# A graph attention layer: the factor exp(0.01 r) moved into A's rows, one-hot selection of r, other cast and halving choices, unread matmuls

## The chip, the cores and the metric

One core of a Trainium2 chip. The metric is the device time in microseconds of one execution of the program. PE is the matmul engine (TensorE), ACT the ScalarE, DVE the VectorE, POOL the GpSimd, SP the engine that issues plain DMAs.

## The reference

x is 2048 x 128, adj 2048 x 2048 (f32, all entries stored), W 128 x 128, a 1 x 256.

```python
XW = X @ W
s_col = XW @ a[0, :f]
s_row = XW @ a[0, f:]
Z1 = leaky_relu(s_row[:, None] + s_col[None, :], negative_slope=0.01)
den = exp(Z1)
num = A @ den
att = where(num != 0, den / where(num != 0, num, 1.0), 0.0)
H = A @ (att @ XW)
out = _layernorm(x + H)          # over the last axis
```

## The kernel before

Write r for s_row and c for s_col. den(i, j) is exp of leaky_relu(r_i + c_j), so it is a plain product exp(r_i) exp(c_j) where r_i + c_j is positive and exp(0.01 r_i) exp(0.01 c_j) where it is negative. The kernel sorts the nodes by r and by c. In sorted order the border between the two branches is a staircase: a block of 128 columns J (sorted by c) has only a few blocks of 128 rows k that hold both branches. Those mixed blocks are computed as true exponents, 31 at most ("slots"), and multiplied on PE; all others go through sums of A's rows weighted with the exponents.

Stages, in order of time:

1. r, c and XW from x and W (L316, f32 matmuls of 512 columns, two records per matmul); ranks of r by comparison on DVE, of c by groups; `place_sorted` (L358) turns ranks into gather indices, perm_r and perm_c, and brings r and c in sorted order (rs, cs).
2. The rows of adj-transposed are gathered in the order of r by POOL's indirect DMAs (`fetch`, L277) in two halves of columns, h = 0 and 1, 16 blocks of 128 x 1024 f32 each. Each block is split in two f16 parts in `A`: the high part (a cast; ACT at L518 for the first half, DVE at L823 for the second) and the residual (DVE, `low_part` at L196). A gathered block of the second half lands in the space of a block of the first half that has its residual.
3. Meanwhile DVE finds the staircase (`staircase`, `staircase_slots`): the row range of each column block and, by a one-hot product over 31 x 16 (the last three operations of `staircase_slots`), the r of each slot (`rslot`). PE spreads c to all partitions (L375, 16 f32 matmuls of 128 columns, semaphore crow_t), ACT copies it to `crow` (L523), and builds the slots' z = r + c (`den_logs`, L538), DVE the leaky_relu of z (L803), ACT its exponent (`den_exps`, L545 and L546, as f16 and as f32), DVE its second f16 part (L809), all in `D`. `weights` (L510, L513) and `weights_low` make the exponents of c (`wgt`); `E` holds the exponents of r, laid out for PE: `add_sums` (L387, L389) multiplies them with each block of A, and `split_sums` takes the results to `sums`.
4. The main loop, 32 tiles t: h = t // 16, J = t % 16, each a 128 x 1024 tile of num. PE: `add_num` (L417, the mixed blocks in a loop at L423, L427), two tiles later `add_bt` (L438, f32: BT += XW_J^T times att), and during the first half `add_sums` of the second half's blocks by the table SUMS_AT. ACT per tile: Square (L588), Ln (L590), Relu of r + c (L570), Exp (L597). DVE: the subtraction (L870) and the product with num (L876). ACT's further work (weights, logs, exps of slot groups 1 to 5) and DVE's casts and residuals (`high_part`, AHEAD = 3 before the loop, then one per tile) are spread over the first 14 tiles by tables. att leaves out the factor exp(0.01 r), which is put into BT at the end (`e01`, made by ACT in tiles 12 and 13; L882 and L898 multiply).
5. BT is turned back (L444), split in two f16 parts (ACT L615, DVE L901) and scattered in node order to DRAM by 16 indirect DMAs of POOL (L296), eight after the first half, eight at the end; SP loads it (L223, `D<-d_b`).
6. H by 192 matmuls (L470) in four quarters of 512 rows, transposed back (L303), added to x, layernorm on DVE (L909 to L919) with a square root on ACT, out by SP.

The order on each engine is the order in which the program is written; nothing reorders it. A queue that waits for a semaphore holds everything written behind it. The one-hot selection in question is written so:

```python
link(V.tensor_tensor(s3, steps[:, 1, :]..., ramp[:, 0:NB]..., ALU.is_equal))
link(V.tensor_tensor(s3, s3, rs[:, :]..., ALU.mult))
V.tensor_reduce(rslot[:, :], s3, AX.X, ALU.add).then_inc(S["slots_ready"], 1)
```

## Time and profile before

| what | value |
|---|---|
| median of 3 runs (lowest, highest) | 340.24 us (340.2, 342.59) |
| profiled execution: its own time | 339.67 us |
| its span, first to last instruction | 337.9 us |
| busy share: PE, ACT, DVE, POOL | 80%, 64%, 59%, 26% |
| first tile's first matmul (t = 0) | 88.48 us |
| second half's first matmul (t = 16) | 182.41 us |
| second row of scatters begins | 271.01 us |
| last product begins | 284.99 us |

The trace is of one execution, 339.67 us by the clock that measures the runs; its span lies inside that. Times in the trace count from the span's first instruction. PE's share is a mean over stages that differ: in some it is always busy, in others it waits for casts, gathers or signals of other engines. The granted clock of PE is 1.00 or 0.50 at a given moment (2.4 or 1.2 GHz); a figure between is the mean of a stretch that has both.

### The profile page before, as it was taken

What the parts mean: (1) busy time and instruction counts of PE and PEld (TensorE: products, weight loads), DVE (VectorE), ACT (ScalarE), POOL (GpSimd) and SP (SyncE); (2) the same over time, 40 slices, a digit from 0 to 9 for tenths busy, and PEclk for the clock granted to TensorE, in tenths of its full rate; (3) what the DMA queues carried; (4) which work ended last, traced back from release to release, by engine and by line L of the source; (5) the groups of instructions that cost most, each with busy time, mean ns of one, the idle gap of its engine ahead of it and who ended that gap; (6) DMA issues with size and microseconds to landing.
All of it is one profiled execution on the core that took longest, in us unless ns stands there. A gap on an engine that the chain in (4) does not pass through costs nothing.

```text
span 337.9 us, 4174 instructions
## 1 busy us (share of the span) xinstructions
PE 270.9 (80%) x1245; PEld 134.1 (40%) x1245; DVE 198.6 (59%) x332; ACT 214.9 (64%) x261; POOL 88.4 (26%) x92
## 2 busy tenths in 40 slices
PE   3792546964787999999998999999999602999991
PEld 2491335421233444444443444444444201444440
DVE  0679899887868869868856563655445510021333
ACT  2396266499589989899889896998889300020101
POOL 5501477788788200000000000470000072000000
PEclk9955557778599999999999999999999965899997
DMA  5001599766566300000000000010000054001111
GB/s 155 0 2 50 158 352 395 256 190 170 180 198 176 116 2 0 1 2 0 0 0 2 0 0 2 19 44 0 2 0 1 2 163 146 1 0 33 31 31 31
DMA packets 13905, 24.60 MB, mean 73 GB/s; under 512 B 1728, under 2 KB 8256, under 8 KB 13888
## 3 DMA queue, kind: packets, MB, share of 16 engines
q0 software_dynamic: 5632, 18.88, 17.1%
q1 hardware_dynamic: 8256, 5.50, 5.7%
q8 instruction: 10, 0.16, 0.2%
q14 instruction: 7, 0.06, 0.1%
HBM read 21.23 MB, written 3.15 MB: 72 GB/s over the span
## 4 chain that ended last, share of the span: by engine, by line
PE 46%; ACT 15%; DVE 12%; issue 7%; POOL 4%; DMA 3%; another core or an unknown queue 1%; ACTq 1%; POOLq 0%; DVEq 0%
PE ps L423 16%; PE ps L470 13%; PE ps L438 9%; DVE stage L870 4%; ACT stage L590 3%; POOL A L277 2%; ACT stage L597 2%; ACT stage L588 2%; ACT A L518 2%; DMA A<-adjT,perm 2%; DVE A L196 2%; POOL d_b L296 2%; DVE stage L876 2%; PE ps L387 2%; PE ps L417 2%
## 5 line engine op out<-in xcount | busy, mean ns | idle before, releaser
L423 PE MATMUL ps<-A,D 128*128 x372 | 87.0, 383 | 0.7 <-issue 0.2
L438 PE MATMUL ps<-stage,xws 128*128 128x512 f32 x128 | 60.4, 594 | 3.5 <-DVE stage L876 3.5
L870 DVE TENSOR_TENSOR stage<-tmp,stage 128x1024 f32<-128x1024 f32 x32 | 39.2, 1225 | 37.0 <-ACT stage L590 32.0
L296 POOL DMA_INDIRECT d_b<-crow,ranku x16 | 18.1, 1132 | 150.2 <-DVE crow L886 102.2
L470 PE MATMUL ps<-A,D 128*128 128x512 f16 x192 | 44.3, 393 | 14.7 <-DMA D<-d_b 14.7
L876 DVE SCALAR_TENSOR_TENSOR stage<-ps,stage 128x1024 f32<-128x1024 f32 x32 | 39.2, 1224 | 24.4 <-ACT stage L597 23.6
L423 PEld LDWEIGHTS ps<-A,D 128*128 x372 | 36.4, 98 | 40.7 <-issue 10.5
L597 ACT ACTIVATE stage<-stage,ebias 128x1024 f32<-128x1024 f32 x32 | 36.8, 1150 | 12.6 <-DVE stage L870 12.6
L277 POOL DMA_INDIRECT A<-adjT,perm x31 | 36.2, 1166 | 18.3 <-issue 9.4
L588 ACT ACTIVATE stage<-ps 128x1024 f32<-128x1024 f32 x32 | 32.5, 1017 | 7.9 <-PE ps L427 7.6
L590 ACT ACTIVATE stage<-stage,epst 128x1024 f32<-128x1024 f32 x32 | 36.8, 1150 | 1.1
L196 DVE TENSOR_TENSOR A<-A 128x1024 f16<-128x1024 f32 x31 | 36.8, 1220 | 0.2
L387 PE MATMUL ps<-A,E 128*128 128x512 f16 x64 | 27.9, 436 | 10.6 <-DVE A L196 10.5
L570 ACT ACTIVATE tmp<-rrow,c 128x1024 f32<-128x1024 f32 x32 | 36.4, 1137 | 0.0
L470 PEld LDWEIGHTS ps<-A,D 128*128 128x128 f16 x192 | 19.2, 101 | 38.4 <-DMA D<-d_b 15.0
L438 PEld LDWEIGHTS ps<-stage,xws 128*128 128x128 f32 x128 | 22.8, 190 | 22.1 <-issue 15.3
L909 DVE TENSOR_TENSOR crow<-stage,ps 128x512 f32<-128x512 f32 x4 | 2.7, 687 | 48.8 <-PE ps L303 48.8
L621 ACT COPY rrow<-ps 128x512 f32<-128x512 f32 x4 | 2.3, 586 | 41.1 <-PE ps L470 41.1
L389 PE MATMUL ps<-A,E 128*96 128x512 f16 x64 | 27.7, 433 | 0.0
L289 POOL DMA_INDIRECT xws<-d_xw,perm x16 | 22.6, 1412 | 4.9 <-issue 4.9
L518 ACT CAST A<-A 128x1024 f16<-128x1024 f32 x16 | 16.4, 1047 | 4.8 <-DMA A<-adjT,perm 3.3
L417 PE MATMUL ps<-sums,wgt 128*128 128x256 f16 x64 | 12.5, 278 | 7.6 <-DVE stage L876 3.7
(167 smaller groups left out, 275.0 us busy)
## 6 DMA issues: line engine op xcount, KB each, us to landing
tmp<-xT SPq DMA_DIRECT2D x4, 256.0 KB, 4.1
d_xw<-stage SPq DMA_DIRECT2D x1, 1024.0 KB, 5.1
D<-d_b SPq DMA_DIRECT2D x4, 256.0 KB, 3.7
out<-crow SPq DMA_DIRECT2D x4, 256.0 KB, 2.3
A<-adjT,perm POOLq DMA_INDIRECT x31, 5.4
xws<-d_xw,perm POOLq DMA_INDIRECT x16
d_b<-crow,ranku POOLq DMA_INDIRECT x16
stage<-wT SPq DMA_DIRECT2D x1, 64.0 KB, 1.8
```

The source lines that it names most:

```text
L196: return engine.tensor_tensor(A[:, h, b, 1, :], raw[n], A[:, h, b, 0, :], ALU.subtract)
L277: nc.gpsimd.indirect_dma_start(out=raw[n], out_offset=None, in_=rows, in_offset=bass.IndirectOffsetOnAxis(ap=perm[:, 0, h, b:b + 1], axis= ...
L387: nc.tensor.matmul(ps[0:R, bank, :], E[:, b, :], A[:, h, b, 0, c * W:(c + 1) * W], start=(b == 0), stop=False, skip_group_check=True)
L423: nc.tensor.matmul(num[bank + c], D[:, d, bass.ds(slot, 1), :], A[:, h, bass.ds(k, 1), a, c * W:(c + 1) * W], start=False, stop=False, ski ...
L438: nc.tensor.matmul(bt[2 * h + c], xws[:, J * FEAT:(J + 1) * FEAT], L_t[t % LRING][:, c * W:(c + 1) * W], start=(J == 0), stop=(J == NB - 1 ...
L470: mm = nc.tensor.matmul(bt[c], B16[:, k, d, :], A[:, c // 2, k, a, c % 2 * W:(c % 2 + 1) * W], start=(k == 0 and i == 0), stop=(k == NB - ...
L570: nc.scalar.activation(lz[t % 2], rrow[:, h * H:(h + 1) * H], ACT.Relu, bias=c99[:, J:J + 1], scale=1.0 - SLOPE).then_inc(S["lz_ready"], 1)
L588: nc.scalar.activation(L, num2[t % 2], ACT.Square, scale=1.0 / 256).then_inc(S["sq_done"], 1)
L590: nc.scalar.activation(L, L, ACT.Ln, bias=epst[:, 1:2]).then_inc(S["ln_done"], 1)
L597: nc.scalar.activation(L, L, ACT.Exp, bias=ebias[:, J:J + 1]).then_inc(S["exp_done"], 1)
L870: V.tensor_tensor(L, lz[t % 2], L, ALU.subtract).then_inc(S["sub_done"], 1)
L876: V.scalar_tensor_tensor(L, num2[t % 2], 1.0 / 256, L, ALU.mult, ALU.mult).then_inc(S["att_ready"], 1)
```

## The change

- **exp(0.01 r) in A's rows.** The cast to the high part takes a scale per partition (`ecol`), the residual becomes one `scalar_tensor_tensor` (raw times ecol minus the high part). Then all exponents are taken relative to it: `den_logs` is a Relu itself, with scale 0.99, so DVE's leaky_relu operations go; three activations for E in place of six (the others are ones, set once by three memsets of POOL); the e01 activations and the multiplication of BT go (BT is copied, c = 2 by DVE, c = 3 by ACT); ebias goes.
- **One-hot r per slot.** One 16 x 31 comparison on DVE, a transpose of rs on PE, a scaled copy on ACT, a small matmul (L435 of the changed kernel) and a copy of 128 x 31 by DVE (`slot_values`, after two residuals).
- **Casts.** Blocks 14 and 15 of the first half are cast by DVE (OWN_CASTS = 2). In the second half one block is cast per tile (CAST_AT), one block ahead of its use; SUMS_AT follows. Weights, logs and exps of the first groups come one tile later; sums of the second half are split after Ln and after the subtraction of tile 14; the transposes of the first BT half come one tile later.
- **Last row block** (J = 15 of h = 1) as two items of 512 columns (ITEMS, 33 in all); the chain of c = 2 goes ahead of that of c = 3.
- **H's last quarter** in two halves (PARTS): 96 matmuls of 256 columns, and copies, layernorm and output by halves.
- **Unread matmuls** (`keep_warm`, 128 x 512, into a bank that is overwritten later): 4 and 5 at the start, 10 ahead of and 4 behind the second `place_sorted`, 4 behind each `add_sums` of first-half blocks 11 to 15, and 18 ahead of the last product, which wait for the first 14 scatters (the last two have a semaphore of their own, b_late).

```diff
-AHEAD = 3
+IDLE_FROM = 11
+OWN_CASTS = 2
+CAST_AT = ((1,), (2,), (3,), (4, 5), (6,), (7, 8), (9,), (10, 11), (12,), (13,), (14,), (15,))
-SUMS_AT = tuple((0,) if t == 0 else (1, 2) if t == 1 else (t,) if 3 <= t < 13 else (13, 14) if t == 13 else (15,) if t == 14 else () for t in range(NB))
+SUMS_AT = ((0,), (), (1,), (2,), (3,), (4, 5), (6,), (7, 8), (9,), (10, 11), (12,), (13,), (14,), (15,), (), ())
+PARTS = ((0, 4), (4, 4), (8, 4), (12, 2), (14, 2))
...
-            return engine.tensor_tensor(A[:, h, b, 1, :], raw[n], A[:, h, b, 0, :], ALU.subtract)
+            return engine.scalar_tensor_tensor(A[:, h, b, 1, :], raw[n], ecol[:, b:b + 1], A[:, h, b, 0, :], ALU.mult, ALU.subtract)
...
+            def keep_warm(count, bank):
+                for _ in range(count):
+                    nc.tensor.matmul(ps[:, bank, :], sums[:, 0:P], sums[:, 0:W], start=True, stop=True)
...
+            pe.wait_ge(S["warm_sb"], 1)
+            keep_warm(4, 5)
             pe.wait_ge(S["in_w"], 32)
...
+            keep_warm(5, 5)
             pe.wait_ge(S["wa_sb"], 1)
...
+            nc.tensor.transpose(num[0][0:NB, 0:P], rs[:, :], ident[:, :]).then_inc(S["p_rst"], 1)
...
+            keep_warm(10, 2)
             place_sorted(1)
+            keep_warm(4, 2)
             pe.wait_ge(S["cs_ready"], 1)
...
             mm.then_inc(S["crow_t"], 1)
-            pe.wait_ge(S["e_hi"], 6)
+            pe.wait_ge(S["slot_hot"], 1)
+            pe.wait_ge(S["rst_sb"], 1)
+            nc.tensor.matmul(num[1][:, 0:NS], rst, slot_hot, start=True, stop=True).then_inc(S["p_slot"], 1)
...
                 add_sums(n)
+                if n >= IDLE_FROM:
+                    for _ in range(4):
+                        nc.tensor.matmul(num[0], E[:, 0, :], A[:, 0, 0, 0, 0:W], start=True, stop=True)
...
+            pe.wait_ge(S["b_out"], 16 * (NB - 2))
+            keep_warm(18, 2)
...
-                nc.scalar.copy(A[:, 0, n, 0, :], raw[n]).then_inc(S["hi_done"], 1)
+                nc.scalar.activation(A[:, 0, n, 0, :], raw[n], ACT.Copy, scale=ecol[:, n:n + 1]).then_inc(S["hi_done"], 1)
...
             den_logs(0)
-            for n in range(CROW + 2, NB - 2):
+            for n in (CROW + 1, CROW + 2):
                 high_part(n)
             den_logs(1)
-            for n in range(NB - 2, NB):
+            for n in range(CROW + 3, NB - OWN_CASTS):
                 high_part(n)
+            den_exps(0)
+            den_exps(1)
             act.wait_ge(S["xw_out"], 16)
             act.wait_ge(S["mask_ready"], 1)
             weights(0)
-            den_exps(0)
-            den_exps(1)
...
-                link(V.tensor_tensor(s3, steps[:, 1, :].unsqueeze(2).to_broadcast([P, NS, NB]),
-                                     ramp[:, 0:NB].unsqueeze(1).to_broadcast([P, NS, NB]), ALU.is_equal))
-                link(V.tensor_tensor(s3, s3, rs[:, :].unsqueeze(1).to_broadcast([P, NS, NB]), ALU.mult))
-                V.tensor_reduce(rslot[:, :], s3, AX.X, ALU.add).then_inc(S["slots_ready"], 1)
+                V.tensor_scalar(slot_hot, steps[0:NB, 1, :], cstt[0:NB, 1:2], None, ALU.is_equal).then_inc(S["slot_hot"], 1)
...
+                V.tensor_scalar(A[:, h, b, 0, :], raw[n], ecol[:, b:b + 1], None, ALU.mult).then_inc(S["hi_dve"], 1)
```

DVE from the end of the staircase to the first tile; before, L794 to L797 are the one-hot product, L196 residuals, L803 leaky_relu, L809 the slots' second halves, L832 `weights_low`:

```order
L794 TENSOR_TENSOR tmp<-spare,cstt 128x496
L796 TENSOR_TENSOR tmp<-tmp,rs 128x496
L797 TENSOR_REDUCE rslot<-tmp 128x31
L196 TENSOR_TENSOR A<-A 128x1024 x8
L803 SCALAR_TENSOR_TENSOR tmp<-tmp 128x1024
L196 TENSOR_TENSOR A<-A 128x1024 x4
L803 SCALAR_TENSOR_TENSOR tmp<-tmp 128x1024
L196 TENSOR_TENSOR A<-A 128x1024 x2
L809 TENSOR_TENSOR D<-tmp,D 128x1024
L196 TENSOR_TENSOR A<-A 128x1024 x2
L832 TENSOR_TENSOR wgt<-stage,wgt 32x512
```

The same stretch after, where L860 is the 16 x 31 comparison, L205 the residual, L865 the copy of the slots' r, L871 the second halves and L887 DVE's own casts:

```order
L860 TENSOR_SCALAR xws<-spare,cstt 16x31
L205 SCALAR_TENSOR_TENSOR A<-A,ecol 128x1024 x2
L865 COPY rslot<-ps 128x31
L205 SCALAR_TENSOR_TENSOR A<-A,ecol 128x1024 x12
L871 TENSOR_TENSOR D<-tmp,D 128x1024
L887 TENSOR_SCALAR A<-A,ecol 128x1024
L205 SCALAR_TENSOR_TENSOR A<-A,ecol 128x1024
L887 TENSOR_SCALAR A<-A,ecol 128x1024
L205 SCALAR_TENSOR_TENSOR A<-A,ecol 128x1024
L871 TENSOR_TENSOR D<-tmp,D 128x1024
L896 TENSOR_TENSOR wgt<-stage,wgt 32x512
```

The one-hot product and both leaky_relu passes are gone, two casts have come in, and the residuals have another form.

ACT behind the second group of slot logs; before, L518 are the casts of blocks 14 and 15, L510 and L513 `weights(0)`, L545 and L546 the exponents:

```order
L518 CAST A<-A 128x1024 x2
L510 ACTIVATE stage<-crow,wbias,cstt 128x128 x4
L513 CAST wgt<-stage 128x512
L545 ACTIVATE D<-tmp,sc 128x1024
L546 ACTIVATE tmp<-tmp,sc 128x1024
L545 ACTIVATE D<-tmp,sc 128x1024
L546 ACTIVATE tmp<-tmp,sc 128x1024
```

After, where L587 are the casts of blocks 12 and 13, L613 and L614 the exponents, L579 and L582 `weights(0)`, L631 the split of the sums:

```order
L587 ACTIVATE A<-A,ecol 128x1024 x2
L613 ACTIVATE D<-tmp,sc 128x1024
L614 ACTIVATE tmp<-tmp,sc 128x1024
L613 ACTIVATE D<-tmp,sc 128x1024
L614 ACTIVATE tmp<-tmp,sc 128x1024
L579 ACTIVATE stage<-crow,wbias,cstt 128x128 x4
L582 CAST wgt<-stage 128x512
L631 CAST sums<-ps 128x512 x2
```

The two pairs of exponents have moved ahead of the weights.

PE from the loop's last tile to the last product; before, L438 is `add_bt`, L444 the transposes of BT, L470 the product, L303 the transposes of H:

```order
L427 MATMUL ps<-sums,wgt 128x256 x2
L438 MATMUL ps<-stage,xws 128x512 x6
L444 MATMUL ps<-ident,rrow 128x128 x8
L470 MATMUL ps<-A,D 128x512 x63
L303 MATMUL ps<-ident,rrow 128x128 x4
```

After, where L500 is `add_bt`, L506 the transposes of BT, L355 the unread matmuls and L537 the product:

```order
L500 MATMUL ps<-stage,xws 128x512 x3
L506 MATMUL ps<-ident,rrow 128x128 x4
L500 MATMUL ps<-stage,xws 128x512
L506 MATMUL ps<-ident,rrow 128x128 x4
L355 MATMUL ps<-sums 128x512 x18
L537 MATMUL ps<-A,D 128x512 x63
L347 MATMUL ps<-ident,rrow 128x128 x4
```

The transposes of c = 2 stand ahead of the last product of c = 3, and 18 unread matmuls stand between BT and the product.

## Rows read from the trace of the kernel before

**Rows 1.** Shares of the chain that ended last, by engine (page, part 4).
```profile
PE 46%; ACT 15%; DVE 12%; issue 7%; POOL 4%; DMA 3%; another core or an unknown queue 1%; ACTq 1%; POOLq 0%; DVEq 0%
```

**Rows 2.** Busy us and instructions of each engine by stage, clock, DMA share, GB/s.
```profile
core 0: us, PE busy (x) PEld busy (x) DVE busy (x) ACT busy (x) POOL busy (x), PEclk, DMA share, GB/s
37.70:57.10 19.40, 9.69 (x52) 7.91 (x52) 17.34 (x62) 12.22 (x18) 15.09 (x15) 0.58 0.89 318
57.10:88.50 31.40, 20.63 (x65) 8.42 (x66) 25.78 (x27) 21.93 (x41) 25.09 (x19) 0.72 0.66 209
...
106.60:182.40 75.80, 74.17 (x312) 35.52 (x312) 58.54 (x60) 69.26 (x81) 5.06 (x4) 1.00 0.06 19
182.40:257.70 75.30, 73.58 (x308) 34.15 (x309) 38.87 (x32) 65.83 (x62) 10.37 (x8) 1.00 0.02 8
...
285.00:289.50 4.50, 4.50 (x11) 1.63 (x12) 0.00 (x0) 0.00 (x0) 0.00 (x0) 0.50 0.42 123
289.50:330.10 40.60, 40.60 (x194) 19.00 (x192) 9.70 (x42) 3.94 (x7) 0.00 (x0) 1.00 0.07 20
```

**Rows 3.** Chain that ended last, 57 to 81 us: start, us, what.
```profile
57.10 4.81 another core or an unknown queue
...
63.70 1.05 ACT A L518
64.75 1.67 ACTq L527
...
76.15 1.56 ACT stage L510 x4
78.26 1.15 ACT D L545
...
80.47 1.23 DVE D L809
```

**Rows 4.** Timeline of PE: start, us, operation, count, idle time before and releaser.
```profile
5.66 5.61 PE L316 MATMUL ps<-tmp,stage 128*128 128x512 f32 x8 [1.99 <-DMA tmp<-xT]
...
49.18 6.09 PE L375 MATMUL ps<-ident,cs 128*128 128x128 f32 x32 [1.26 <-DVE cs L687]
...
88.48 0.61 PE L417 MATMUL ps<-sums,wgt 128*128 128x256 f16 x2 [2.00 <-DVE sums L855]
...
182.41 0.39 PE L417 MATMUL ps<-sums,wgt 128*128 128x256 f16 x2 [1.36 <-DVE sums L855]
...
202.04 1.09 PE L444 MATMUL ps<-ident,rrow 128*128 128x128 f32 x8 [0.73 <-DVE rrow L882]
```

**Rows 5.** Chain that ended last, 260 to 283 us.
```profile
260.81 1.01 ACT stage L588
...
266.83 1.98 PE ps L438 x4
...
271.01 0.97 POOL d_b L296
...
279.93 2.24 DMA d_b<-crow,ranku
```

**Rows 6.** Timeline of DVE, 55 to 96 us.
```profile
55.03 0.67 DVE L794 TENSOR_TENSOR tmp<-spare,cstt 128x496 f32<-128x496 f32 x1
...
57.03 9.16 DVE L196 TENSOR_TENSOR A<-A 128x1024 f16<-128x1024 f32 x8
...
89.47 0.69 DVE L823 CAST A<-A 128x1024 f16<-128x1024 f32 x1
...
95.45 1.22 DVE L870 TENSOR_TENSOR stage<-tmp,stage 128x1024 f32<-128x1024 f32 x1
```

**Rows 7.** Groups by line and shape: busy us, mean ns, idle before.
```profile
L803 DVE SCALAR_TENSOR_TENSOR tmp<-tmp 128x1024 f32<-128x1024 f32 x2 | 2.4, 1224 | 2.9 <-ACT tmp L538 2.9
```

**Rows 8.** Timeline of DVE at the end.
```profile
331.47 0.69 DVE L909 TENSOR_TENSOR crow<-stage,ps 128x512 f32<-128x512 f32 x1 [4.75 <-PE ps L303]
...
334.06 1.12 DVE L919 TENSOR_SCALAR crow<-crow,spare,rest 128x128 f32<-128x128 f32 x4
```

More of the change, by code:

```diff
@@ L153, in graph_attention_layernorm @@
         raw = raw_late + raw_late[1:] + [spare[:, :]]
-        e01 = crow
         lz = [tmp[:, 0:H], tmp[:, H:N]]
@@ L236, in _ @@
             nc.gpsimd.memset(E[:, :, :], 0.0).then_inc(S["e_zero"], 1)
+            pool.wait_ge(S["e_zero"], 1)
+            Ef = E[:, :, :].rearrange("p b r -> p (b r)")
+            for g in range(3):
+                o = 32 * g + NB
+                nc.gpsimd.memset(Ef[:, o:o + (R + 1) * (NB - 1) + 1:R + 1], 1.0).then_inc(S["e_zero"], 1)
             pool.wait_ge(S["const"], 3)
@@ L413, in add_num @@
                 if t >= 2:
-                    pe.wait_ge(S["att_ready"], t - 1)
-                for c in range(2):
+                    pe.wait_ge(S["att_ready"], att_before(t))
+                for c in cols:
                     o = h * H + c * W
@@ L436, in add_bt @@
                 pe.wait_ge(S["att_ready"], t + 1)
-                for c in range(2):
-                    nc.tensor.matmul(bt[2 * h + c], xws[:, J * FEAT:(J + 1) * FEAT], L_t[t % LRING][:, c * W:(c + 1) * W],
+                for c in range(c0, c0 + nc_):
+                    nc.tensor.matmul(bt[2 * h + c], xws[:, J * FEAT:(J + 1) * FEAT], L_t[t % LRING][:, (c - c0) * W:(c - c0 + 1) * W],
                                      start=(J == 0), stop=(J == NB - 1)).then_inc(S["bt_added"], 1)
@@ L445, in transpose_b @@
                 return mm
-            for t in range(2 * NB):
+            for t in range(LAST):
                 add_num(t)
@@ L585, in _ @@
+            for t in range(LAST):
+                J = ITEMS[t][1]
+                L = L_t[t % LRING][:, 0:wide(t)]
                 act.wait_ge(S["num_ready"], t + 1)
                 if t >= LRING:
-                    act.wait_ge(S["bt_added"], 2 * (t - LRING + 1))
-                nc.scalar.activation(L, num2[t % 2], ACT.Square, scale=1.0 / 256).then_inc(S["sq_done"], 1)
+                    act.wait_ge(S["bt_added"], added_upto(t - LRING + 1))
+                nc.scalar.activation(L, num_of(t), ACT.Square, scale=1.0 / 256).then_inc(S["sq_done"], 1)
@@ L636, in _ @@
             V = nc.vector
+            V.memset(sums[:, 0:W], 0.0).then_inc(S["warm_sb"], 1)
             dve.wait_ge(S["p_wa"], 1)
@@ L833, in weights_low @@
                                 ).then_inc(S["w_lo"], 1)
-            for n in range(8):
+            residual(0)
+            residual(1)
+            slot_values()
+            for n in range(2, NB - OWN_CASTS):
                 residual(n)
-            leaky_relu(0)
-            for n in range(8, 12):
+            den_halves(0)
+            for n in range(NB - OWN_CASTS, NB):
+                high_part(n)
                 residual(n)
-            leaky_relu(1)
-            residual(12)
-            residual(13)
-            den_halves(0)
-            residual(14)
-            residual(15)
+            den_halves(1)
             weights_low(0)
-            den_halves(1)
-            leaky_relu(2)
             V.tensor_scalar(c99[:, :], cs[:, :], 1.0 - SLOPE, None, ALU.mult).then_inc(S["bias_ready"], 1)
-            V.tensor_scalar(ebias[:, :], cs[:, :], SLOPE, sc[:, 7:8], ALU.mult, ALU.add).then_inc(S["bias_ready"], 1)
             def split_sums(c):
```

292 lines of the change are left out of this document (159 added, 133 removed).

## The prediction

> **What bounds the kernel now.** I read the chain that ended last first: PE holds 46% of it, ACT, DVE and issue share 34% [rows 1], so PE is the bound in some stages only. The busy time by stage tells which [rows 2]. From 106.6 to 257.7 PE is busy 74.17 of 75.80 and 73.58 of 75.30 us at clock 1.00: the 32 tiles are PE's, as is the last product (40.60 of 40.60 from 289.5). Between perm_r and the first tile PE is busy 9.69 of 19.40 us (clock 0.58) and 20.63 of 31.40 (clock 0.72): there a chain over ACT and DVE ends last. From 285.0 the last product's first 11 matmuls run at clock 0.50.
>
> That early chain is the main term. ACT ends its tenth cast at 57.10 and idles 4.81 us for crow_t, which the profile can only call an unknown queue [rows 3], though the last matmul before that semaphore was over at 49.18 + 6.09 = 55.27 [rows 4]. The signal came 6.64 us after that end, in a stretch in which the gather keeps the DMA engines 0.89 busy [rows 2]; no row says why, so both ends are kept below. After it come the copy of crow, a cast of 1.05, a register load of 1.67 to 66.42 and the staircase exponents; DVE gets them at 80.47 [rows 3], and the first tile starts at 88.48 [rows 4].
>
> **The change part by part.** The sum is made on the profiled run, 339.67 us; the median of the runs is 340.24, so 0.57 is added at the end.
>
> Start. Nine unread matmuls run while x arrives. The eight row passes take 5.61 us [rows 4]; four passes of that shape take 1.98 where the clock is full [rows 5], so eight 3.9 there. Gain 1.7 if the clock is raised, 0 if not, and all that follows moves: cs_ready and the gather too.
>
> One-hot of r. Three DVE operations from 55.03 to 57.03 go, so the residuals start 2.0 us earlier [rows 6]; in their place stand one 16x31 operation, a transpose, a copy on ACT and one small matmul. What I expect to be late next is ACT, which already lets DVE idle 2.9 ahead of its first leaky_relu [rows 7]: the 2.0 us alone are worth nothing. The new small matmul waits on PE behind L375, and the sums wait behind it; they are not late there.
>
> The long chain to the first tile. L375's 32 passes, from 49.18, run at half clock first. With the unread matmuls ahead of them I take the full clock: eight transposes of that shape take 1.09 [rows 4], some 0.116 each, 3.7 for 32. They start at 47.5 and end at 51.2. Held as long as before (6.64) crow_t comes at 57.8; copy (61.91 to 63.70: 1.8) and load (1.67) follow without the cast that stood between them: 61.3 against 66.42. From there to 80.47 were 14.05 us; now the group-0 weights (76.15 to 78.26) stand behind the exponents, minus 2.1, one cast fewer is ahead of them, minus 1.05, and each of four casts takes a pointer scale: the nearest rows are the plain cast, 1.05, and an ACT pass with a pointer, 1.15 [rows 3], so plus 0.4 at most, which I take. DVE has the exponents at 72.6. Their halves take 1.15; then blocks 14 and 15 are DVE's own, and three such pairs took 89.47 to 95.45 [rows 6], 1.99 each: 77.7. Block 15's sums on PE at full clock 0.9, the 2.00 that the first tile waited for the split sums [rows 4], and 0.5 because DVE has the second halves and weights_low ahead of them: **the first tile at 81.1, minus 7.4**, the 1.7 of the start included. DVE gains nothing more from the leaky_relu operations that go (1.224 each [rows 7]), since it waits for ACT there.
>
> The residual becomes an operation with a scale and two SBUF inputs of f32 and f16; no row has this form. The nearest is L803, f32 with f32, which takes 1.224 [rows 7] while the residuals take 9.16 for eight, 1.15 each [rows 6]: I take equal. Above it the bound is twice that, 2.3 (a rival below); below, nothing, since both read 1024 elements once. The Trainium skill (Vector Engine (DVE) Microarchitecture Reference, section 7, Points that are easy to get wrong) says that `S2S2D2_STT` "with two non-bf16 SBUF sources halves throughput". By that rule the time would be the slower rival's. L803 reads two f32 sources and shows no halving [rows 7], which speaks against it, but both of its sources are one tensor.
>
> First half. The three casts ahead of tile 0's subtraction become one; they held it until 95.45 [rows 6], where some 1.3 us are to be had. The first tile at full clock saves up to 1.3. Splitting the second half's sums earlier takes the 1.36 us of idle time ahead of tile 16 [rows 4]. Against it: the cast is now one block ahead of its use, not three, so PE's sums wait for a residual of their own tile, and weights, logs and exps of the first groups crowd in tiles 1 to 6. The bounds are 0 and minus 4.0; since PE's own work (74.17 of 75.80) can't shrink in most of it, I take **minus 1.5**.
>
> Second half. BT's halves are copied, not multiplied, at nearly the same cost; the transposes come one tile later, so PE no longer waits 0.73 for DVE ahead of them [rows 4], and with a little issue time around it and 0.3 at tile 16 I count **minus 1.35** (0 to minus 1.7). The e01 activations (ACT) and the ebias work go at no gain: PE ends last there.
>
> Tail of the loop. From Square of the last block (260.81) to the first scatter (271.01) are 10.2 us in one line [rows 5]. With the block in halves, the first half's five elementwise steps have 512 columns. The five take 6.02 now (260.81 to 266.83); a DVE pass of 512 columns takes 0.69 [rows 8], of 1024 1.22 [rows 6], so I take 0.57 of it, 3.4, and 0.15 for hand-overs that don't shrink: 2.45 less. Of the four passes of 1.98 [rows 5] two are left, but the copy of c=2 was already released by the first two, so this counts 0.3 only. Nothing of the second half's chain is late: the scatters of c=2 keep POOL for four intervals of 1.275, and it needs 2.5. **Minus 2.75** (minus 1.5 to minus 3.5).
>
> Before the last product. 18 unread matmuls wait for the first 14 scatters. POOL's last scatter began at 279.93 and landed 2.24 later [rows 5]; two intervals earlier the fourteenth is there, 279.6, and the product's data at 285.0. At half clock 11 matmuls took the 4.5 us to 289.5, and the other 181, with transposes among them, 40.60, 0.22 each [rows 2]. So 11 unread ones at 4.5 and 7 at 0.22 are 6.0 us: the product starts 0.6 late and has 2.1 less to do: **minus 1.5** (plus 2.0 to minus 2.1).
>
> The last quarter in halves. 96 matmuls of 256 columns replace 48 of 512: the same columns; their weight loads lie under the matmuls as now (PEld 19.00 in 40.60 [rows 2]). After the last one, the copy, transposes and layernorm handle two blocks: the addition 0.69 becomes 0.4, the last four scalings 1.12 become two, 0.56 [rows 8]; with the rest 2.0 from rows of that kind, less 0.35 for the transposes of the part ahead: **minus 1.65** (plus 0.5 to minus 2).
>
> Sum: -7.4 - 1.5 - 1.35 - 2.75 - 1.5 - 1.65 = -16.15. 339.67 becomes 323.5, and with 0.57, **324.1**.
>
> **The rivals.**
> 1. crow_t is held by the gather, not for a time: it comes as before from the gather's end, 1.7 earlier than 61.91, at 60.2. For it: the wait ended as the gather thinned out (share 0.89, then 0.66 [rows 2]). Against: the eight residuals from 57.03, each behind a signal of ACT, ran without a pause meanwhile [rows 6]. 2.4 later: 326.5.
> 2. crow_t is not held at all (another PE instruction stands behind it now): ACT copies right after its tenth cast, 57.10 - 1.7 = 55.4, 2.4 sooner: 321.7.
> 3. The unread matmuls do not raise the clock, so that part of the change doesn't do what it says. Then 1.7 at the start, 2.4 in L375, 2.1 in block 15's sums and tile 0 are not gained, and 18 matmuls at half clock (0.41 each, 7.4) start the product 2.0 late, 3.5 worse than counted: 9.7, 333.8. Against it: the clock rose to 1.00 after 11 matmuls of this width [rows 2].
> 4. Slower: the new residual takes two passes, 2.3 us. From 53.3 fourteen end at 85.5, when the exponents have waited since 72.6, and blocks 14 and 15 add 2.3: the first tile is 15.2 late; in the loop DVE, busy 58.54 of 75.80 [rows 2], gets 1.15 more in most tiles, some 4 us. 343.3; above the time of before from about 2.15 us per residual. The Trainium skill's rule above is this case.
>
> **How the numbers follow.** The forecast has 0.45 (its own range 320 to 328, from the bounds of its terms, which are not all met at once), rival 1 0.18, rival 2 0.13, rival 3 0.10, rival 4 0.06; 0.08 is left for what I don't see, half of it beyond 332. A range of 317 to 332 holds the forecast, rivals 1 and 2 and most of what lies between; it leaves out rivals 3 and 4 and a tail, about 0.2. One per cent, 3.4 us, is what can be told from no change: faster 0.91, same 0.03, slower 0.06.
>
> **What would show it.** In the trace after: L375's row near 3.7 us and ACT's wait for crow_t near 2.4; the new residuals near 1.15 each from 53.3; the first tile near 81 and tile 16 near 173.5; POOL's second row of scatters near 258, not 271.0; the last product at clock 1.00 from its first matmul, and after it 6 us to the end. The prediction is wrong if crow_t's delay is something else than assumed, if the residual costs over 1.4 us (then DVE ends last before the first tile), or if the crowded tiles 1 to 6 give back what the start gains.

## The result, and the profile after

The changed kernel ("after" below) takes **355.29 us** (median of 10 runs, 349.03 to 356.19); the kernel before took 341.31 beside it (10 runs, 340.2 to 342.69). The ratio is 1.026, 95% interval 1.022 to 1.030: slower, where 324.1 was forecast. The profiled run took 347.97 with a span of 346.2. Kernels of this family scatter from run to run, and ratios here are of runs within 1.5% of a kernel's fastest, so a median that holds others too can say more than the ratio beside it.

Part 4 of the page of the changed kernel, shares of the chain that ended last; it answers to [rows 1], where the unknown queue had 1%:

```profile
PE 41%; ACT 19%; DVE 11%; another core or an unknown queue 7%; issue 6%; POOL 4%; DMA 2%; ACTq 1%; POOLq 0%; DVEq 0%
```

The stages of the changed kernel (busy us and instructions of PE, PEld, DVE, ACT, POOL; clock; DMA share; GB/s), which answer to [rows 2]:

```profile
0.00:36.06 36.06, 25.85 (x223) 18.48 (x223) 24.18 (x76) 19.45 (x27) 10.89 (x31) 0.66 0.24 66
...
53.00:78.30 25.30, 20.88 (x86) 8.13 (x86) 24.30 (x23) 19.36 (x33) 20.12 (x18) 1.00 0.84 276
78.30:91.10 12.80, 0.01 (x1) 0.00 (x0) 1.39 (x3) 1.94 (x6) 9.56 (x11) 0.70 0.78 232
91.10:110.80 19.70, 9.30 (x31) 3.26 (x32) 5.17 (x6) 8.33 (x11) 7.95 (x8) 0.76 0.46 145
...
297.35:340.60 43.25, 43.25 (x255) 24.97 (x253) 11.64 (x50) 4.60 (x9) 0.00 (x0) 1.00 0.11 32
340.60:346.20 5.60, 0.44 (x2) 0.20 (x2) 1.93 (x8) 0.67 (x2) 0.00 (x0) 0.71 0.12 35
```

From 78.30 to 91.10 PE is busy 0.01 us, DVE 1.39 and ACT 1.94; only POOL and the DMA engines work on. By stage, after minus before: first tile +2.6 (91.12 against 88.48 [rows 4]), although the gather starts 1.7 earlier (36.06 against 37.74); its distance to the third tile +9.0 (19.66 against 10.69); from there to tile 16 +3.5; tile 16 to the last tile -1.3; that to the first scatter -1.7 (11.59 against 13.31); scatter to product +0.2; product to the end -4.1. The sum is the +8.3 between the spans. All that is lost lies between 78 and 198 us, the larger part of it in two waits of ACT. Its timeline (start, us, operation, idle time before and releaser):

```profile
55.52 1.85 ACT L592 COPY crow<-ps 128x2048 f32<-128x2048 f32 x1
...
89.16 1.07 ACT L631 CAST sums<-ps 128x512 f16<-128x512 f32 x2 [13.77 <-remote]
...
104.75 1.02 ACT L662 ACTIVATE stage<-ps 128x1024 f32<-128x1024 f32 x1 [10.95 <-remote]
```

The copy of crow, which came at 61.91 before, follows ACT's tenth cast at once: crow_t is not held. Then L631 waits for p_sums, the semaphore that PE's last matmul of the first half's sums raises. The timeline of PE in the same kernel shows when what it waits for was ready:

```profile
47.74 4.53 PE L430 MATMUL ps<-ident,cs 128*128 128x128 f32 x32
...
77.06 0.38 PE L447 MATMUL ps<-A,E 128*96 128x512 f16 x1
...
91.12 0.61 PE L479 MATMUL ps<-sums,wgt 128*128 128x256 f16 x2 [12.81 <-issue]
...
103.21 0.38 PE L485 MATMUL ps<-A,D 128*128 x1 [4.41 <-issue]
103.91 0.52 PE L485 MATMUL ps<-A,D 128*128 x1 [0.32 <-issue]
104.61 1.86 PE L485 MATMUL ps<-A,D 128*128 x4 [0.18 <-issue]
```

The last matmul of the sums ended at 77.06 + 0.38 = 77.44, and ACT got its signal at 89.16, 11.7 us later. PE's own line stops too: 4.41 us within tile 1, between matmuls that wait for nothing shown, then one per 0.70. The second wait of ACT is for num_ready, the semaphore of a finished tile: tile 0's last matmul ended at 94.32, and ACT starts on it at 104.75, 10.4 us later. It looks like what crow_t did in the kernel before (6.64 us behind 55.27 [rows 4]), at another place and for longer. What differs there is POOL. Its timeline in the kernel before:

```profile
61.63 1.98 POOL L289 DMA_INDIRECT xws<-d_xw,perm  x1 [0.30 <-issue]
63.92 1.96 POOL L277 DMA_INDIRECT A<-adjT,perm  x1 [0.31 <-issue]
66.18 0.95 POOL L289 DMA_INDIRECT xws<-d_xw,perm  x1 [0.30 <-issue]
```

and in the changed one:

```profile
61.77 0.94 POOL L309 DMA_INDIRECT A<-adjT,perm  x1 [0.30 <-issue]
63.02 0.95 POOL L321 DMA_INDIRECT xws<-d_xw,perm  x1 [0.30 <-issue]
64.28 0.94 POOL L309 DMA_INDIRECT A<-adjT,perm  x1 [0.31 <-issue]
```

In both DVE runs residuals at that time: before until 66.2 [rows 6], after from 55.63 to 70.5. In these rows an indirect DMA takes POOL 1.98 us under the old residuals and 0.95 under the new ones, as with DVE idle. The starts tell the same: 2.29 us from one to the next against 1.25. The 31 DMAs of the second half's gather (from the first xws on) follow one another by 1.67 us on average before and by 1.33 after.

### The profile page after: what moved, and what is told of

It reads as the page before. It is cut to its first block, busy times and chain, and to the rows that moved or that the text cites. A ratio compares the mean times of both kernels' runs of the same rounds, so it can differ in the third digit from the quotient of the medians.

```text
span 346.2 us, 4420 instructions
## 1 busy us (share of the span) xinstructions
PE 283.3 (82%) x1357; PEld 142.7 (41%) x1357; DVE 197.2 (57%) x328; ACT 213.8 (62%) x262; POOL 80.0 (23%) x95
## 4 chain that ended last, share of the span: by engine, by line
PE 41%; ACT 19%; DVE 11%; another core or an unknown queue 7%; issue 6%; POOL 4%; DMA 2%; ACTq 1%; POOLq 0%; DVEq 0%
PE ps L485 13%; PE ps L537 12%; PE ps L500 8%; DVE stage L940 4%; ACT stage L664 3%; ACT stage L676 3%; ACT stage L662 3%; POOL A L309 2%; DVE A L205 2%; DMA A<-adjT,perm 2%; PE ps L355 2%; ACT A L587 2%; DVE stage L951 1%; ACT zlate L579 1%
## 5 line engine op out<-in xcount | busy, mean ns | idle before, releaser
L940 DVE TENSOR_TENSOR stage<-tmp,stage 128x1024 f32<-128x1024 f32 (+1 forms) x33 | 39.3, 1192 | 46.3 <-ACT stage L664 43.9
L500 PE MATMUL ps<-stage,xws 128*128 128x512 f32 x128 | 60.3, 593 | 0.0
L951 DVE SCALAR_TENSOR_TENSOR stage<-ps,stage 128x1024 f32<-128x1024 f32 (+1 forms) x33 | 39.3, 1192 | 23.8 <-ACT stage L676 23.6
L676 ACT ACTIVATE stage<-stage,sc 128x1024 f32<-128x1024 f32 (+1 forms) x33 | 37.0, 1122 | 16.0 <-DVE stage L940 16.0
L662 ACT ACTIVATE stage<-ps 128x1024 f32<-128x1024 f32 (+1 forms) x33 | 32.7, 991 | 16.6 <-remote 11.0
L537 PE MATMUL ps<-A,D 128*128 128x512 f16 (+1 forms) x240 | 42.4, 336 | 0.0
L205 DVE SCALAR_TENSOR_TENSOR A<-A,ecol 128x1024 f16<-128x1024 f32 x31 | 39.1, 1291 | 0.3
L664 ACT ACTIVATE stage<-stage,epst 128x1024 f32<-128x1024 f32 (+1 forms) x33 | 37.0, 1123 | 1.1
L639 ACT ACTIVATE tmp<-rrow,c 128x1024 f32<-128x1024 f32 (+1 forms) x33 | 36.6, 1110 | 0.0
L537 PEld LDWEIGHTS ps<-A,D 128*128 128x128 f16 x240 | 23.5, 98 | 17.8 <-DMA D<-d_b 0.2
L500 PEld LDWEIGHTS ps<-stage,xws 128*128 128x128 f32 x128 | 22.8, 190 | 17.1 <-issue 15.1
L355 PE MATMUL ps<-sums 128*128 128x512 f16 x41 | 15.8, 556 | 9.2 <-DMA d_b<-crow,ranku 7.9
L479 PEld LDWEIGHTS ps<-sums,wgt 128*128 128x128 f16 x64 | 5.8, 98 | 39.6 <-issue 25.8
```

The lines of the kernel that those rows point to most:

```text
L205: return engine.scalar_tensor_tensor(A[:, h, b, 1, :], raw[n], ecol[:, b:b + 1], A[:, h, b, 0, :], ALU.mult, ALU.subtract)
L500: nc.tensor.matmul(bt[2 * h + c], xws[:, J * FEAT:(J + 1) * FEAT], L_t[t % LRING][:, (c - c0) * W:(c - c0 + 1) * W], start=(J == 0), stop= ...
L537: mm = nc.tensor.matmul(h_sum(p), B16[:, k, d, :], A[:, c // 2, k, a, c % 2 * W + o:c % 2 * W + o + n * P], start=(k == 0 and i == 0), sto ...
L639: nc.scalar.activation(lz[t % 2][:, 0:wide(t)], rrow[:, o:o + wide(t)], ACT.Relu, bias=c99[:, J:J + 1], scale=1.0 - SLOPE).then_inc(S["lz_ ...
L662: nc.scalar.activation(L, num_of(t), ACT.Square, scale=1.0 / 256).then_inc(S["sq_done"], 1)
L664: nc.scalar.activation(L, L, ACT.Ln, bias=epst[:, 1:2]).then_inc(S["ln_done"], 1)
```

## The experiments

A signal is called held here when the engine that waits for it gets it several us after the end of the matmul that raises it. Each kernel has one trace, so a hold is known from one run of each.

Theories. **Line**: the 20 unread matmuls between the sums (L456) delay PE's signals. **Density**: the residual's new form lets POOL issue its indirect DMAs faster, and PE's signals and instructions are held while POOL issues them back to back. **Bytes**: it is the gather's traffic that holds them. **Form**: the new residual itself does it, by some port or queue.

### The line theory (e1 to e4)

e1: the changed kernel without the unread matmuls between the sums.

```
-IDLE_FROM = 11
+IDLE_FROM = NB
```

> The changed kernel without the 20 unread matmuls behind the sums of blocks 11 to 15; all else stays. In the trace of the changed kernel the signal p_sums left 11.7 us after the matmul that gives it (77.4, seen at 89.1), and num_ready of tile 0 10.6 us late. Line theory: PE's signals leave in the order of its instructions, during the gather more slowly than PE can issue, and the unread matmuls lengthen the line. Then p_sums comes within 3 us of 77.4, the first tile near 80 to 82, and the time is 333 to 340. Gather theory: the gather alone holds the signals, whatever stands on PE. Then p_sums is again seen near 89, the first tile near 91, and the time is 347 to 355.

353.55 us (348.0 to 358.73, before 343.05; ratio 1.020, 1.009 to 1.030), the profiled run 358.73. p_sums is held for 20 us, longer than with them. PE's last matmul of the sums in e1, and below it ACT's timeline:

```profile
85.96 0.59 PE L447 MATMUL ps<-A,E 128*96 128x512 f16 x1 [0.82 <-issue]
```

```profile
80.24 0.62 ACT L582 CAST wgt<-stage 128x512 f16<-128x512 f32 x1
106.58 1.07 ACT L631 CAST sums<-ps 128x512 f16<-128x512 f32 x2 [25.73 <-remote]
```

e2: all unread matmuls of the early part out (also `keep_warm(4, 5)`, `(5, 5)`, `(10, 2)`, `(4, 2)`).

> The changed kernel without any unread matmul ahead of the main loop (the 4, 5, 10, 4 and 20); the 18 ahead of the last product stay. Line theory: fewer instructions still, p_sums prompt, but the start is 1.7 us later and PE at half clock more often: first tile 81 to 84, time 333 to 339. Gather theory: p_sums near 89 to 91, time 347 to 355.

347.85 us (339.82 to 356.87; ratio 0.993, 0.987 to 0.999); six of its ten runs took 346.3 or more, longer than any run of the kernel before beside it (345.53 at most). In its profiled run, 341.27, crow_t was held from 54.36 to 63.13 and a later signal 3.9 us.

e3: the kernel before with the 20 unread matmuls.

```
                 add_sums(n)
+                if n >= 11:
+                    for _ in range(4):
+                        nc.tensor.matmul(num[0], E[:, 0, :], A[:, 0, 0, 0, 0:W], start=True, stop=True)
```

> The kernel before with 20 unread matmuls added, 4 behind each of the sums of blocks 11 to 15, nothing else changed. Line theory: p_sums, prompt in the kernel before (0.05 us after its matmul, at 86.5), is now held for several us, the first tile comes at 91 to 98 in place of 88.5, and the time is 343 to 352. Gather theory: p_sums stays prompt since it is at the same place in the gather; PE at full clock gains 0 to 2 us: 338 to 341.

342.37 us, ratio 0.996 (0.992 to 1.000): no difference, and p_sums comes promptly; POOL is braked in e3 as in the kernel before. e4: the 20 as 40 of 256 columns.

> The changed kernel with each four unread matmuls of 512 columns behind the sums made eight of 256: the same columns, twice the instructions. Line theory: the hold of p_sums grows by a third or more, to 15 us or over, time 351 to 365. Gather theory, or one by which PE's busy time matters: hold 11 to 12 us as in the changed kernel, time 347 to 355.

356.79 us (340.28 to 357.03), p_sums held from 95.95 to 104.79: 8.8 us, not the 15 that the line theory asked for, though the time lies in its range, since the sums themselves had crept from 76 us on. As the cause of the hold the line theory falls: it comes without these matmuls (e1), and in e3 they don't bring it. Whether they lengthen a hold once POOL issues densely is not shown: e1 speaks against it, the times of e2 and e4 for it.

### Which form lets POOL issue faster (e5, e6, e9)

e5: the kernel before with the two-operator form, its scale a constant.

```
-            return engine.tensor_tensor(A[:, h, b, 1, :], raw[n], A[:, h, b, 0, :], ALU.subtract)
+            return engine.scalar_tensor_tensor(A[:, h, b, 1, :], raw[n], 1.0, A[:, h, b, 0, :], ALU.mult, ALU.subtract)
```

> The kernel before with the residual written in the new form (scalar_tensor_tensor, times 1.0, minus the high part), nothing else. In the trace of before an indirect DMA of POOL takes 1.95 to 1.98 us while DVE runs residuals and 0.95 while DVE idles; in the changed kernel 0.94 to 0.95 under the new residuals. Dense-POOL theory: the new form no longer slows POOL, POOL issues the second half's gathers back to back, and PE's signals are held while it does. Then POOL's spans are 0.95 from 60 us on, the second half's gather ends by 102 in place of 112, holds of PE's signals of several us appear between 65 and 105, and the time is 342 to 356 and scattered. Rival (the hold comes from PE's earlier or fuller clock, or from the new order on ACT and DVE): POOL gets faster all the same, but no hold but that of crow_t, and the time is 339 to 343.

341.25 us, ratio 1.001 (0.999 to 1.003). POOL's timeline in e5 still has the long DMAs, so this expectation of a freed POOL failed:

```profile
62.58 1.98 POOL L289 DMA_INDIRECT xws<-d_xw,perm  x1 [0.30 <-issue]
64.86 1.95 POOL L277 DMA_INDIRECT A<-adjT,perm  x1 [0.30 <-DVE A L196]
```

e6: the changed kernel with the old residual (the reverse line).

> The changed kernel with the residual in the old form (tensor_tensor); the low parts of A are left without the scale exp(0.01 r), so the sums they enter are other ones, at the same cost. Dense-POOL theory: POOL is slowed to 1.95 again while DVE runs residuals, but DVE is done with them by 77 us, so holds may still come after that: time 328 to 345, p_sums less late than in the changed kernel. Rival: nothing changes, 347 to 356.

337.32 us, ratio 0.987 (0.982 to 0.993). The long DMAs are back (1.98 at 60.90, 1.95 at 63.18), the first tile starts at 82.09, and one hold is left: num_ready of tile 3, whose matmul ended at 101.22, comes at 110.34 (9.1 us, in 6.9 of which ACT idles), so a hold needs no residual of the new form. PE's and ACT's rows in e6 (the profile names a later matmul of L489 as releaser, since that one ended last):

```profile
100.84 0.38 PE L489 MATMUL ps<-sums,wgt 128*128 128x256 f16 x2
...
110.34 1.02 ACT L662 ACTIVATE stage<-ps 128x1024 f32<-128x1024 f32 x1 [6.93 <-PE ps L489]
```

e9: the kernel before with nothing but the form changed, its scale a pointer to a column of ones (`rest[:, 0:1]` in place of `1.0` in e5's line).

> The kernel before with the residual as scalar_tensor_tensor whose scale is a pointer to a column of ones (the changed kernel's form; with an immediate 1.0 POOL was still slowed to 1.98 and nothing was held). Dense-POOL theory: POOL's indirect DMAs take 0.95 under the residuals from 60 us on, the second half's gather ends near 102 in place of 112, PE's signals between 65 and 105 are held by several us in at least some executions, and the time is scattered, 341 to 356. Rival (the hold needs the changed order on PE and ACT): POOL is faster, nothing but crow_t is held, 337 to 341.

**363.86 us**, ratio **1.062** (1.057 to 1.067): this one part, by itself, costs more than the whole change. POOL's timeline in e9:

```profile
63.25 0.95 POOL L289 DMA_INDIRECT xws<-d_xw,perm  x1 [0.31 <-issue]
64.51 0.94 POOL L277 DMA_INDIRECT A<-adjT,perm  x1 [0.30 <-issue]
65.75 0.95 POOL L289 DMA_INDIRECT xws<-d_xw,perm  x1 [0.30 <-issue]
```

and PE's, in which the block's sums wait for nothing that the profile shows:

```profile
80.71 0.38 PE L387 MATMUL ps<-A,E 128*128 128x512 f16 x1
81.50 0.38 PE L389 MATMUL ps<-A,E 128*96 128x512 f16 x1 [0.41 <-issue]
83.62 0.59 PE L387 MATMUL ps<-A,E 128*128 128x512 f16 x1 [1.74 <-issue]
85.75 0.59 PE L389 MATMUL ps<-A,E 128*96 128x512 f16 x1 [1.54 <-issue]
88.58 0.59 PE L387 MATMUL ps<-A,E 128*128 128x512 f16 x1 [2.24 <-issue]
```

They start at steps of 0.7 us and its multiples, where the three just ahead of 81.50 followed one another by 0.22. The first tile starts at 111.01. So it is the pointer, not the second operator, that takes the brake off POOL where its DMAs follow one another directly.

### Density against bytes and form (e7, e10, e15, e8, e11)

e7: the changed kernel with two small POOL operations of 128x16, that nothing reads, behind each indirect DMA of the second half's gather.

```
                 fetch(NB + b)
+                rest_of(2)
                 nc.gpsimd.indirect_dma_start(
...
+                rest_of(2)
```

with, for each of them,

```
+                    pool.wait_ge(S["pad"], len(rested))
+                    nc.gpsimd.tensor_tensor(rest[:, :], cstt[:, 4:4 + NB], cstt[:, 4:4 + NB], ALU.add).then_inc(S["pad"], 1)
```

> The changed kernel with two small operations (128 x 16) on POOL behind each of the 32 indirect DMAs of the second half, so that they are issued about every 1.9 us in place of 1.25. Dense-POOL theory: no hold of p_sums or num_ready over 2 us, first tile near 80 to 82, time 324 to 332. Rival (PE's own instructions, or the gather's bytes however spaced): holds stay, 345 to 356.

**328.57 us** (327.65 to 329.49), ratio **0.964** (0.959 to 0.968). POOL's timeline in e7:

```profile
68.09 1.92 POOL L332 DMA_INDIRECT xws<-d_xw,perm  x1
...
84.15 0.97 POOL L332 DMA_INDIRECT xws<-d_xw,perm  x1
85.14 0.80 POOL L320 TENSOR_TENSOR rest<-cstt 128x16 f32<-128x16 f32 x2
86.08 0.96 POOL L309 DMA_INDIRECT A<-adjT,perm  x1
```

and ACT's, with both signals prompt:

```profile
55.35 1.87 ACT L605 COPY crow<-ps 128x2048 f32<-128x2048 f32 x1
...
77.32 1.07 ACT L644 CAST sums<-ps 128x512 f16<-128x512 f32 x2 [2.09 <-PE ps L460]
```

No signal is held any more. The first row shows that the pauses act in two ways: two of them take 0.52 us while DVE runs no residual, and beside the residuals, which run until 70.4 in e7, the spaced DMAs themselves take 1.80 to 1.92 us again, under the pointer form. The mean distance becomes 2.5, where 1.9 was expected. So e7 shows what spacing does, by whichever part, and not what a pause of a given length does. It also spreads the bytes as well as the issues. e10 tells these apart: the changed kernel, whose second-half gather issues as many DMAs, each of a block of A fetching 128x128 in place of 128x1024.

```
+                if NB <= n < 2 * NB - 1:
+                    nc.gpsimd.indirect_dma_start(
+                        out=raw[n][:, 0:FEAT], out_offset=None, in_=d_xw,
...
```

> The changed kernel in which the gathers of the second half's blocks 0 to 14 fetch 512 bytes per row (of XW) in place of 4096; the rest of those blocks keeps what lay there, so num of the second half is another one. POOL issues as many DMAs, as densely, but with a fifth of the bytes. Issue theory (POOL's dense issuing holds PE's signals): p_sums and num_ready held by 5 us or more as in the changed kernel, 343 to 356. Bytes theory (the gather's traffic holds them): no hold over 2 us after 65 us, first tile near 79 to 81, 323 to 331.

345.94 us (333.62 to 354.76; the runs lie too far apart for a ratio; the trace is of a run of 344.75). The stages of e10 (columns as above), the last matmul of tile 1, and the row of ACT that waits for it:

```profile
80.00:90.00 10.00, 4.99 (x24) 2.00 (x22) 6.41 (x9) 4.61 (x9) 7.87 (x8) 1.00 0.19 49
90.00:100.00 10.00, 6.67 (x24) 2.38 (x22) 3.11 (x3) 4.36 (x4) 7.56 (x9) 0.83 0.18 47
```

```profile
95.25 0.38 PE L494 MATMUL ps<-sums,wgt 128*128 128x256 f16 x2
...
105.94 1.02 ACT L667 ACTIVATE stage<-ps 128x1024 f32<-128x1024 f32 x1 [11.06 <-remote]
```

Up to 100 us the DMA share is 0.18 to 0.19 at 47 to 49 GB/s; from 95 to 101, inside the hold, it is 0.21 at 55 GB/s, against 0.77 and 231 in the changed kernel from 78.30 to 89. The signal is held for 10.3 us all the same: high traffic is not needed for a hold of the second half, and the bytes theory falls as its cause. The signal p_sums, though, comes 1.4 us after its matmul in e10 (81.46, then 82.84), so whether traffic adds to the holds stays open. e10 keeps the number of DMAs and of rows, so it doesn't separate POOL's issuing from what each row does later in the queue.

e15: e9 with e7's pauses.

> e9 (the kernel before with the residual's scale as a pointer, 363.86) with two small POOL operations behind each DMA of the second half. Dense-POOL theory: the holds between 65 and 105 are gone and the time is back at that of the kernel before or lower, 335 to 343. Rival (the new residual itself is what slows PE): 355 to 366.

340.18 us, ratio 0.997 (0.994 to 1.000), against 1.062 without the pauses: the form theory falls as well. The same residual costs no more than the old one once POOL pauses.

e8: the kernel before with one such pause behind each DMA of the *first* half.

> The kernel before with one small operation on POOL behind each indirect DMA of the first half (about 1.55 us each in place of 1.25). Dense-POOL theory: the signal crow_t, 6.64 us late before, comes within 2 us of its matmul; the gather of the first half ends some 4 us later, so the time stays within 338 to 343. Rival: crow_t is held as before.

338.0 us, ratio 0.989 (0.983 to 0.995). ACT's timeline in e8: the copy of crow follows the last cast, where the kernel before waited 4.81 [rows 3]. That the spacing did it is not shown: ACT waits for crow_t in twelve of the fifteen traces without pauses in the first half, but not in the changed kernel, e7 and e14, and no run cuts the first half's bytes.

```profile
58.81 1.04 ACT L530 CAST A<-A 128x1024 f16<-128x1024 f32 x1 [0.22 <-DMA A<-adjT,perm]
59.77 1.86 ACT L535 COPY crow<-ps 128x2048 f32<-128x2048 f32 x1
```

e11: e7 with one operation in place of two.

> The changed kernel with one small POOL operation behind each of the second half's 32 DMAs (two gave 328.57 with no hold). If less room is enough: no hold, and blocks 5 to 8 land earlier, 325 to 328. If the room was just enough: holds of some us in some executions, 328 to 345.

335.0 us, ratio 0.975 (0.971 to 0.978); crow_t was held in its profile (53.96 to 63.09), nothing later. The distance between the DMAs goes with the holds. It is the mean from the first xws row to the last of the gather's 31 rows of POOL's timeline; the third column counts the longest row of distances under 1.5 us among the second half's DMAs:

```
kernel               distance us   row   what is held after 65 us (longest)
e1                   1.32          15    p_sums 20.0
after                1.33          13    p_sums 11.7, num_ready 10.4
e4                   1.34          16    p_sums 8.8, and the sums before it
e9                   1.35          9     sums at 0.7 us a step and worse, first tile 111.0
e10                  1.42          9     num_ready 10.3
e2                   1.50          10    3.9
e6                   1.57          9     num_ready 9.1
e8                   1.63          4     nothing
before, e5, e3       1.65 to 1.71  3, 4  nothing
e11                  2.10          2     nothing
e7, e15, e14         2.52 to 2.65  0     nothing
e13, e12             2.77, 2.84    0     nothing
```

The row separates the kernels more clearly than the mean: nine and more with a hold, four and fewer without. The old residual breaks the rows up as long as DVE runs residuals; in e6 the row of nine begins at 89.0, when they have become rare. How many it takes is not shown: no run lies between four and nine. For crow_t in the first half neither figure orders the runs.

### Towards a better kernel, and what the unread matmuls are worth (e12 to e14)

e12: e7 with DVE's casts two blocks ahead of their use, since PE waits for residuals in e7 (shown in the next section).

```
-CAST_AT = ((1,), (2,), (3,), (4, 5), (6,), ...
+CAST_AT = ((2,), (3,), (4, 5), (6,), ...
...
             residual(NB)
+            high_part(NB + 1)
+            residual(NB + 1)
```

> The changed kernel with two small POOL operations behind each DMA, and casts and residuals of the second half two blocks ahead of their sums in place of one (two before the loop). In the spaced kernel PE waited four times for a residual in tiles 0 to 6, 6.5 us in all. If that is what the loop lost: 3 to 5 us less than 328.6, 323.5 to 326. If the waits only move to DVE's longer queue (1.2 us later subtraction in tile 0): 327.5 to 330.

329.6 us (325.46 to 333.84), ratio 0.953 (0.946 to 0.959): the lowest ratio, by a median no better than e7's. From its first tile to tile 16 it takes 94.5 us (84.34 to 178.87), e7 97.5 and the kernel before 93.9: the loop gets back 3 us of what it had lost. crow_t was held in the profiled run (50.84 to 59.85), so its first tile came 4.5 us later than e7's; whether the other runs differ by this is not shown. e13: e12 with one pause in the first half too.

> As e12 (two small POOL operations behind each DMA of the second half, casts two blocks ahead), and one behind each DMA of the first half. Dense-POOL theory: crow_t and p_slot, held 4.1 and 5.5 us in e12, come within 2 us of their matmuls; the slot exponents start up to 4 us earlier, but the first half's gather ends 4 us later, so 324 to 331. Rival: those two are held for another reason (the gather's bytes) and stay late, 328 to 334.

336.57 us, ratio 0.982 (0.973 to 0.990). No signal is held, but POOL itself is, under DVE's residuals; its timeline in e13:

```profile
55.63 12.66 POOL L309 DMA_INDIRECT A<-adjT,perm  x1
68.31 0.23 POOL L320 TENSOR_TENSOR rest<-cstt 128x16 f32<-128x16 f32 x1
```

Block 12 then comes late (ACT waits 3.96 for it at 72.11), and the first tile starts at 85.84, not 79.81. e14: e7 without any unread matmul.

> The spaced kernel of e7 (328.57) without any unread matmul (the 4, 5, 10, 4, 20 and 18). By the prediction's terms they give 1.7 at the start, 2.4 in L375 if crow_t decides, 2.1 in the last sums and tile 0 and 1.5 ahead of the last product: 333 to 337. If, with room on POOL, crow_t doesn't decide: 331 to 333.

333.94 us, ratio 0.979 (0.973 to 0.986). Against e7 the spans differ by 6.1 us: 2.2 at the first tile, 1.7 from the last tile to the first scatter, and 2.2 from there to the end, where the product begins at half clock. The 1.7 lie where e7 has no unread matmul either; what causes them is not shown. The stages of e14:

```profile
281.00:285.50 4.50, 4.50 (x11) 1.54 (x11) 0.00 (x0) 0.00 (x0) 0.00 (x0) 0.50 0.41 117
285.50:326.00 40.50, 40.50 (x240) 23.62 (x239) 11.62 (x50) 4.60 (x9) 0.00 (x0) 0.99 0.07 20
```

## Why the prediction was wrong

**The step that failed** is the residual: "I take equal". It was costed as work of DVE alone, by its own duration, and that estimate was nearly right. What failed is that the old form was also a brake on POOL: with the form alone changed the kernel before goes from 343.5 to 363.86 us (e9), and with POOL spaced it is back at 340.18 (e15). The rows of POOL, 1.98 us under residuals and 0.95 beside them, were in the trace of before, and the prediction gave them no weight. It stood beside a second misjudgement: of crow_t's 6.64 us it said "no row says why". POOL issues the first half's DMAs one per 1.4 us then, and in e8, which spaces them, the wait is gone, though it is gone in the changed kernel without that too. A hold of this kind was seen once, so the prediction priced its end at one signal (rivals 1 and 2), and didn't ask what would put the next signals into the same state. Its own sign of being wrong, "crow_t's delay is something else than assumed", is what came true. Neither the forecast nor a rival held the result; it lay in the 0.08 left for what was not seen, and of the 24 us between it and the profiled run, 20.0 go in e7, where no signal is held (span 326.2 against 346.2).

The other terms can be read in e7, where nothing is held (e7 minus before; after in brackets where it is undisturbed):

- Start: the gather 1.7 earlier (1.7 in after) as counted; the eight row passes take 3.67, where 3.9 was counted from [rows 5].
- The long chain: the first tile at 79.81, 81.1 forecast, -8.7 against -7.4. The 32 passes that spread c (L430) took 4.53 in after and 3.84 in e7, 3.7 forecast. crow_t came with no hold, as in **rival 2**; that it did so in these two traces is luck as far as the runs show, since it was held again in e11 and e12. The residuals took 1.24 to 1.29 rather than 1.15, and DVE ended blocks 14 and 15 at 76.3 in after (76.2 in e7), 77.7 forecast.
- Rival 4's price is refuted. After's group of residuals (busy, mean ns):

```profile
L205 DVE SCALAR_TENSOR_TENSOR A<-A,ecol 128x1024 f16<-128x1024 f32 x31 | 39.1, 1291 | 0.3
```

  The rule of the Trainium skill (Vector Engine (DVE) Microarchitecture Reference, section 7) that this form with two non-bf16 SBUF sources halves throughput does not hold here if it is read as twice the old residual, as rival 4 had it: 1291 ns, not near 2300. Against what rate the page means the half no run shows.
- First half of the loop: -1.5 forecast, +3.6 measured, though "0 and minus 4.0" were given as bounds. This is the second failed term. The cause that was named against it outweighed the rest: the cast is only one block ahead, and with two blocks ahead (e12) 3 us come back. Groups of PE in e7, first tile to tile 16, idle time last:

```profile
L458 PE MATMUL ps<-A,E 128*128 128x512 f16 x32 | 12.2, 381 | 6.5 <-DVE A L205 6.5
...
L492 PE MATMUL ps<-sums,wgt 128*128 128x256 f16 x33 | 6.5, 279 | 3.9 <-DVE sums L928 1.7 <-DVE stage L964 1.5 <-issue 0.7
```

  and in the kernel before:

```profile
L387 PE MATMUL ps<-A,E 128*128 128x512 f16 x32 | 12.1, 379 | 0.0
...
L417 PE MATMUL ps<-sums,wgt 128*128 128x256 f16 x32 | 6.4, 283 | 5.5 <-DVE stage L876 3.3 <-DVE sums L855 2.0
```

  PE waits 6.5 us for residuals where it waited for none, and gets back 1.6 ahead of the tiles and some in busy times, which overlap.
- Second half: -1.2 (-1.3), forecast -1.35.
- Tail: -1.7 (-1.7), forecast -2.75, within its bounds. The copy of the first half's product waits for PE (0.43 us ahead of DVE's copy at 259.88 in e7), whose line the prediction had taken to be free there.
- Before the last product: its start +0.5 (+0.2), 0.6 forecast; it runs at clock 1.00 from its first matmul, so **rival 3** is refuted, and e14, where it begins at 0.50, shows what that is worth. From the product to the end -4.1 (-4.1), forecast -3.75 in two terms.

The sum in e7 is -11.7 of -16.15 forecast. The first half alone gives up 5.1 and the tail 1.05; the long chain and the end give 1.3 and 0.35 back. The change without the hold is a gain of some 11 us; with it, a loss.

What stays open: by what path POOL's issuing holds PE. The runs show that long rows of dense issue go with the holds and that spacing ends them under the same residual (e7, e15), that high traffic is not needed (e10), and that the new residual is not needed either (e6). They don't separate the issuing itself from what follows each DMA at the same rate, such as the handling of its rows or its completion, and the spacing was made in one way only, by small operations of which each waits for the one before. Code loading goes on in none of these holds: in those of after (78 to 92), e1 (82 to 107), e9 (81 to 106) and e10 (95 to 106) all DMA packets are of q0, the queue of the indirect DMAs. The runs don't show why one signal is held and the next is not, nor why p_sums in after came at 89.16 while POOL still issued. The scatter of runs with dense issue (339.8 to 358.7 in e1, e2 and e4) agrees with holds that differ from run to run; only one run of each has a trace.

## What to carry to other kernels

When an operation on one engine takes a new form, look at what the engines beside it do while it runs, not only at its duration: here a form 0.1 us longer halved the time of POOL's DMA issues, and what that set off cost the kernel before 20 us (e9). Where a wait ends on a queue that the profile can't name while GpSimd issues indirect DMAs back to back, pause the issuing with a cheap operation before reworking the waiting chain. And a wait whose cause no row shows should be priced as something that can come back at the next signal, not as a constant of its place.

## What the runs showed of the hardware

- An indirect DMA of 128 rows takes POOL 0.94 to 0.95 us with DVE idle and, where the DMAs follow one another directly, under most of the `scalar_tensor_tensor` residuals with a pointer scale (after, e9). Under `tensor_tensor`, or the same form with a constant, it takes 1.95 to 1.98 (before, e5, e6).
- The pointer form does not always leave POOL free: with small POOL operations in between, the DMAs beside it took 1.75 to 1.94 us (e7, e11, e12, e14, e15), the one beside the first two residuals of after 2.52 (at 53.57), and one in e13 12.66.
- While POOL issued such DMAs nine and more in a row with less than 1.5 us between their starts, signals of finished matmuls reached ACT 3.9 to 20 us late, and in the longest holds PE's own matmuls fell to steps of 0.7 us and its multiples, at 55 GB/s too (e10, 95 to 101). The last holds ended 1.5 to 4.0 us after POOL's last issue (e6: 107.89 + 0.95 to 110.34; after: 100.35 + 0.95 to 104.75; e1: 101.63 + 0.95 to 106.58).
- With four such distances in a row at most, no signal was held after 65 us (before, e3, e5, e7, e8, e11 to e15).
